# First half of an attention and routed feed-forward kernel: comparisons first, then selection matrix, then normalization

### What is the reference?

```python
xn = layernorm(x)                            # x: (8, 512, 256), no scale or shift
out = x + attention(xn) + ffn(xn)
# attention: 16 heads, 4 key/value heads, rotary, linear position bias, softmax, output projection
# ffn (routed): half of each sequence's 512 rows is chosen
scores = xn @ w_router                       # (8, 512)
top_scores, top_idx = top_k(scores, 256)
selected = xn[top_idx]
h = gelu(selected @ W1 + b1)                 # F = 1024
processed = h @ W2 + b2
ffn = xn.at[top_idx].add(sigmoid(top_scores)[:, None] * processed)
```

### What does the change do?

VectorE compares all four tiles at once right behind the statistics, builds `Gm`, and normalizes only then; the router scores come behind `GT`, and the low part of W1 (in the second step) behind the scores. GpSimd waits for the normalization of `n` before it computes `xl` of `f`. TensorE selects the high part (`select(0, xh)`) ahead of the transposes of `xn`. In the second step GpSimd's residual waits for the low part of W1, and the load of W2 is issued once the second sequence is in.

```diff
@@ SyncE
         for n, w in enumerate(("W1", "W2")):
+            if n == 1:
+                sp.wait_ge(x_in[1], 16)
             sp.dma_start(stage[:, n], dram[w]).then_inc(w_in[n], 16)
@@ GpSimd
             if f is not None:
+                if isinstance(f, int) and f == 1:
+                    pool.wait_ge(w_lo, 1)
                 residual(f, par)
...
             if f is not None and b is not None:
+                if n is not None:
+                    pool.wait_ge(xn_done, TT * (n + 1))
                 low_part(f, par)
@@ VectorE
-                compare(f, par, range(TT) if second else (0,))
+                compare(f, par, range(TT))
             if second:
                 statistics(n, 1 - par)
-            if n is not None and not second:
-                normalize(n, 1 - par)
             if f is not None:
-                if not second:
-                    compare(f, par, range(1, TT))
                 dve.wait_ge(cmp_done, 2 * TT * (f + 1))
...
                 dve.tensor_scalar(wt[:, par], th[:, par], 0.5, 0.5, ALU.mult, ALU.add).then_inc(wt_done, 1)
-            if second:
+            if n is not None:
                 normalize(n, 1 - par)
-                weight_lo(0, W1l, W1h)
-            if n is not None:
-                (router scores of n, four tensor_tensor_reduce)
             if b is not None:
                 for r in range(RT):
                     dve.wait_ge(yh_done, RT * b + r + 1)
...
                     dve.tensor_scalar(GT[:, par, r], bank_row[:], iotac[:, r:r + 1], None,
                                       ALU.is_equal).then_inc(gt_done, 1)
+            if n is not None:
+                (router scores of n, four tensor_tensor_reduce)
+            if second:
+                weight_lo(0, W1l, W1h)
@@ TensorE
+            if f is not None and b is not None:
+                pe.wait_ge(g_done, TT * (f + 1))
+                pe.wait_ge(xh_done, f + 1)
+                pe.wait_ge(sel_done, 2 * f)
+                select(0, xh)
             if n is not None:
                 (transposes of xn)
-            if f is not None and b is not None:
-                pe.wait_ge(g_done, TT * (f + 1))
-                pe.wait_ge(xh_done, f + 1)
-                pe.wait_ge(sel_done, 2 * f)
-                select(0, xh)
```

More of the change, by code:

```diff
@@ L429, in step @@
                                       ALU.is_equal).then_inc(gt_done, 1)
+            if n is not None:
+                dve.wait_ge(xn_done, TT * (n + 1))
+                if isinstance(n, int) and n == 0:
+                    dve.wait_ge(c_in, CONSTANTS)
+                for t in range(TT):
+                    dve.tensor_tensor_reduce(out=prod[:, t], in0=xn[:, 1 - par, t], in1=router[:], scale=1.0, scalar=0.0,
+                                             op0=ALU.mult, op1=ALU.add,
+                                             accum_out=score[:, 1 - par, t:t + 1]).then_inc(score_done, 1)
+            if second:
+                weight_lo(0, W1l, W1h)
             if b is not None:
```

### What did one profiled run look like?

The page is one execution under the profiler, slowest core; times in us unless marked ns, Lnnn a source line. Parts: engine busy times, 40 slices in busy tenths (PEclk is TensorE's granted clock), DMA queues, the critical chain, the costliest instruction groups (busy, mean ns, idle before and its releaser), DMA issues.

```text
span 1172.6 us, 17877 instructions
## 1 busy us (share of the span) xinstructions
PE 1088.3 (93%) x5456; PEld 719.1 (61%) x5456; DVE 849.1 (72%) x1255; ACT 552.8 (47%) x811; POOL 740.2 (63%) x404
## 2 busy tenths in 40 slices
PE   3978996689999999999999999999999999999997
PEld 2978996445465646574656565656565666566454
DVE  7989894667867776778777876776777677867632
ACT  4634552225445444545454545454545454545553
POOL 4355451236767576768675868585858585858674
PEclk9989999679999999999999999999999999999998
DMA  5522312754435543554365436453545364535400
GB/s 193 180 109 72 120 61 73 153 139 104 105 86 138 118 112 87 136 117 113 86 144 117 113 82 147 108 122 83 142 104 126 81 150 102 127 70 127 108 11 18
DMA packets 86427, 128.37 MB, mean 109 GB/s; under 512 B 27498, under 2 KB 45420, under 8 KB 85872
## 3 DMA queue, kind: packets, MB, share of 16 engines
q1 hardware_dynamic: 86384, 127.85, 44.6%
HBM read 22.43 MB, written 16.78 MB: 33 GB/s over the span
## 4 chain that ended last, share of the span: by engine, by line
PE 73%; DVE 5%; issue 2%; SPq 1%; DMA 1%; POOL 1%; ACT 0%; DVEq 0%; POOLq 0%; ACTq 0%
PE a_bank_o L1265 20%; PE a_bank_s L1251 12%; PE a_bank_m L1226 10%; PE a_bank_s L1252 9%; PE a_bank_f L1162 7%; PE a_bank_f L1191 7%; PE a_bank_d L1276 5%; PE a_bank_f L1179 2%; DVE a_straight L1019 2%; DVE a_mx L1042 2%; DVE a_ks L1034 1%; DMA a_swapped<-a_qs 1%; POOL a_psum L858 0%; DVE a_q L998 0%; PE a_bank_m L1201 0%
## 5 line engine op out<-in xcount | busy, mean ns | idle before, releaser
L1042 DVE TENSOR_REDUCE a_mx<-a_bank_m 128x2 f32<-128x1024 f32 x251 | 306.3, 1220 | 214.6 <-PE a_bank_m L1226 213.6
L961 ACT ACTIVATE a_p<-a_bank_s 128x1024 f32<-128x1024 f32 x256 | 262.6, 1026 | 357.7 <-PE a_bank_s L1252 342.7
L858 POOL TENSOR_TENSOR a_psum<-a_psum,a_p 128x1024 f32<-128x1024 f32 x128 | 309.2, 2415 | 23.3 <-ACT a_p L961 17.6
L854 POOL TENSOR_TENSOR a_psum<-a_p 128x1024 f32<-128x1024 f32 x64 | 157.3, 2457 | 248.9 <-PE a_bank_d L1276 130.6
L1265 PE MATMUL a_bank_o<-a_p,a_v 128*64 128x512 f32 x1024 | 252.1, 608 | 0.1
L1251 PE MATMUL a_bank_s<-a_q,a_k 68*128 68x512 f32 x512 | 219.1, 428 | 3.5 <-DVE a_mx L1042 1.6
L1252 PE MATMUL a_bank_s<-a_q,a_k 128*128 128x512 f32 x512 | 203.8, 398 | 0.0
L1226 PE MATMUL a_bank_m<-a_k,a_q 66*128 66x512 f32 x502 | 166.4, 413 | 22.6 <-DVE a_mx L1042 15.6
L1251 PEld LDWEIGHTS a_bank_s<-a_q,a_k 68*128 68x128 f32 x512 | 96.8, 189 | 135.3 <-issue 85.4
L1265 PEld LDWEIGHTS a_bank_o<-a_p,a_v 128*64 128x64 f32 x1024 | 63.7, 137 | 121.1 <-issue 118.0
L1226 PEld LDWEIGHTS a_bank_m<-a_k,a_q 66*128 66x128 f32 x502 | 90.8, 192 | 55.7 <-DVE a_mx L1042 28.6
(11 more groups left out here) (158 smaller groups left out, 1682.8 us busy)
## 6 DMA issues: line engine op xcount, KB each, us to landing
a_q<-a_qs SPq DMA_DIRECT2D x128, 256.0 KB, 4.3
a_swapped<-a_qs SPq DMA_DIRECT2D x128, 128.0 KB, 2.3
a_q<-a_qs SPq DMA_DIRECT2D x128, 128.0 KB, 2.3
a_k<-a_ks SPq DMA_DIRECT2D x96, 128.0 KB, 3.9
kept_xT<-scratch_xt SPq DMA_DIRECT2D x8, 1024.0 KB, 5.0
x<-in_x SPq DMA_DIRECT2D x8, 512.0 KB, 4.0
scratch_xt<-xTh SPq DMA_DIRECT2D x8, 512.0 KB, 4.4
scratch_xt<-xTl SPq DMA_DIRECT2D x8, 512.0 KB, 5.1
```

The lines of the kernel that those rows point to most:

```text
L854: pool.tensor_tensor(psum[:], p[:, 0], p[:, 1], ALU.add).then_inc(psum_done, 1)
L858: pool.tensor_tensor(psum[:], psum[:], p[:, kt], ALU.add).then_inc(psum_done, 1)
L961: act.activation(p[:, kt], bank_s[:], ACT.Exp).then_inc(exp_done, 1)
L1042: dve.tensor_reduce(mx[:, parity, 2 * i:2 * i + 2], bank[:], axis=AX.X, op=ALU.max).then_inc(max_done, 1)
```

### What were the times without the change?

| | us |
|---|---|
| median of the runs | 1174.99 |
| profiled execution, its own time | 1174.46 |
| span of its trace | 1172.6 |
| TensorE matmul busy | 1088.3 (93%) |
| VectorE busy | 849.1 (72%) |
| GpSimd busy | 740.2 (63%) |
| ScalarE busy | 552.8 (47%) |

### What was predicted before the run?

Two full streams, TensorE (18.73 us) and VectorE (18.95) of a 21.20 us step, hand over to each other, most dearly at the ranks. Saving 2.9 us in six steps gives 1175 - 17 = 1158 us, 1152 to 1168 in 8 of 10.

### What happened to the run time?

Change in run time: -1.6%.

The changed kernel takes 1157.1 us against 1175.17 us (medians of four runs each); the ratio is 0.9839, with a 95% interval of 0.9823 to 0.9854. One of the four runs of the changed kernel took 1523.92 us at a mean granted clock of 0.654, in a slow state of the chip, and the ratio is taken without it. The profiled execution took 1157.43 us with a span of 1155.6 us, 17.0 us less than before. The second half of the program was neither changed nor much moved in itself: VectorE's last residual add of the first half ends at 194.36 us before (start 193.48 plus 0.88) and at 176.37 us after (175.49 plus 0.88), 18.0 us earlier, so the whole gain stands there and some 1 us of it is given back behind.

What follows compares the result with a forecast made beforehand.

Steps and rivals of the forecast that it cites:

- TensorE waits for the ranks, because the normalization runs beside gl and three comparison pairs stand behind it: First-half steps: normalization takes 4.46 us beside gl, 1.38 without; ranks come 2.47 us late, TensorE waits 14.9 us in six steps.
- The rank wait, 2.5 us a step, goes: TensorE before the rank transposes: the wait of about 2.5 us a step goes, overlapping with VectorE's saving.
- VectorE saves about 3 us a step, 4.46 minus 1.38: VectorE's stream in a step: normalization behind the comparisons, when gl is nearly done, saves about 3 us, overlapping with the rank wait.
- Gm might run beside the end of gl: VectorE's Gm in a step: named as something against the gain, with no size given.
- The scores right before the residual add are a cost: End of VectorE's step: scores now stand right before the residual add, counted against the gain, with no size of their own.
- A higher clock shrinks TensorE's own 18.73 us: TensorE's busy time in a step: 18.73 us shrinks at a higher clock, so that a step of about 18.3 us fits.
- the 0.9 us that the eight matmuls behind the wait could give: TensorE after the rank wait: eight matmuls take 2.06 us against 1.12 before it; up to 0.9 us regained.
- The start may gain or lose a microsecond: Start of the kernel: the reordered W1 and W2 parts may gain or lose a microsecond.
- The six steps: First half: each step falls 2.9 us, from 21.2 to about 18.3; over six steps 17 us.
- The way in which the time was to end on the other side: VectorE and GpSimd collide at Gm and normalization, late scores delay residual add, start costs 3 us: 1178 us; slower's chance 0.04.

### Why was the prediction right in the sum, and what it misread?

The main cause of the gain is that three moves together take most of VectorE's instructions that work from SBUF, the on-chip memory, out of the time in which GpSimd computes gl and xl; PSUM is the memory that the matmuls write. The moves are: all comparisons ahead of the normalization, xl behind the normalization, and the router scores behind GT. These three alone took the kernel from 1175.8 to 1157.9 us, where the whole change takes 1157.1. With all of the change but the first it took 1178.0 us, with all but the second 1165.7, and with the first two alone 1171.1.

The forecast was 1158 us, by 2.9 us in each of six steps; measured were 1157.1 us. That the sum came so near is in part luck, since terms that were off made up for each other. Point by point:

- **TensorE waits for the ranks, because the normalization runs beside gl and three comparison pairs stand behind it.** Right. Holding gl behind the normalization, with the order as it was, shortened the normalization from 4.46 to 1.39 us, took the wait away and brought the kernel to 1166.0 us.
- **The rank wait, 2.5 us a step, goes.** It went, but that is not what made the time: with the comparisons moved and nothing else the wait was gone too, and the kernel took 1173.0 us. TensorE waited 11.6 us for the normalized rows instead of 14.9 us for the ranks.
- **VectorE saves about 3 us a step, 4.46 minus 1.38.** Mis-sized. Its busy time in a step fell from 18.95 to 17.41 us, by 1.5 us, since Gm took over half of the collision: 3.06 us instead of 1.38, beside the end of gl. The forecast said that Gm might run beside the end of gl, and put no price on it.
- **The scores right before the residual add are a cost.** This is the step that failed: the place is one of the three parts of the cure. Ahead of yl and GT a score instruction stood beside xl and took 2.59 us instead of 0.41, and TensorE waited 13.0 us in all for yl. Moving the scores behind GT took the kernel from 1171.1 to 1157.9 us. The trace of the kernel before had the price: in VectorE's second step a score instruction beside GpSimd's residual took 2.56 us. At the new place the scores cost little: TensorE's wait for the residual add is 1.7 us in the whole first half.
- **A higher clock shrinks TensorE's own 18.73 us.** Right, and larger than said: busy time fell to 17.42 us, 1.3 us a step against the 0.9 us that the eight matmuls behind the wait could give. The granted clock of such a step was 0.92 on average before, between the levels of 1.2 and 2.4 GHz, and 1.00 after. But of the fifth to eighth step every other one had a clock of 1.00 before as well; the one of 100.49 to 120.41 us took 19.92 us with TensorE busy for 17.37, and 17.76 with 17.43 after, so there the gain of 2.2 us is idle time alone.
- **The start may gain or lose a microsecond.** With the whole change, the third step starts 3.1 us earlier, but that hardly lasts: the fourth starts at 47.77 us, and at 48.27 with the three moves alone, where nothing was done to the start. In both kernels GpSimd began gl of the third step at the same time, at 36.27 and 36.24 us. With the start alone the kernel took 1176.4 us: gl began just ahead of the normalization instead of behind it, the normalization took 5.21 us instead of 3.34, and TensorE waited 4.17 us for the ranks of that step instead of 1.06.
- **The six steps.** They gained 15.6 us, not 17, and unevenly: nothing in the third, 4.4 us in the fourth, 11.4 us in the four behind it. The 3.1 us of the start stand in for the gain that the third step didn't make. With the three moves alone and the start as before, the third step took 19.04 us instead of 21.49 and the six steps gained 17.8 us: there the term was right.

The way in which the time was to end on the other side, that the collision only moves to Gm and the normalization, was no idle rival. It is what the new order alone did (1173.0 us, Gm at 5.03 us), and what the order with xl held back did (1171.1 us, a score instruction at 2.59 us).

The Trainium skill, in "SBUF — State Buffer", section "Who interferes with whom", says that VectorE and GpSimd share one pair of ports, that an instruction of VectorE in a two-port mode, or one with two inputs in SBUF beside a GpSimd instruction that reads SBUF, contends for it, and that the one which comes second stands still until the first has ended. The traces agree: the score instruction of 2.59 us ended within 0.3 us of xl's end, Gm and the normalization lengthened only beside gl or xl, and the comparisons, yl and GT, which take their long input from PSUM, took the same 0.75, 0.42 and 1.40 us beside them as elsewhere. GpSimd stood still too where it came second: its residual of the second sequence, begun 0.16 us behind the low part of W1 (2.28 us), which has two inputs in SBUF, took 4.67 us, where that of the first sequence took 2.34.

Left open is what the selection ahead of the transposes and the start edits are worth on top of the three moves: 1157.1 against 1157.9 us is within the intervals. That gl holds the third step of the whole change is read from when gl starts; no run moved gl there.

### What carries over to other kernels?

When two engines get in each other's way over memory, moving one instruction out of the collision can move the next one in, as it did here twice: lay both streams side by side in time, and give the other engine's stretch to the instructions that don't contend, here those that read their long input from PSUM. Hold the off-path engine back with a wait if that is what it takes; one such wait alone was worth 10 us here. And the wait that the profile names is not yet the price: here the rank wait alone, when it went, was replaced by one of 11.6 us for the next tile, since VectorE, which computes both, still lost its time to the collision, with Gm at 5.03 us.

### What did the runs show of the hardware?

- One VectorE instruction pays for a whole GpSimd instruction: a score of 0.41 us took 2.59 us beside an xl of 2.53 us. Four Gm instructions, 1.38 us in all, took 5.03 us beside gl and xl. GpSimd hardly suffers from such short ones: its four gl took 1.32 us each beside the normalization (125 to 131 us of the kernel before), and 1.29 us each in the last step of the changed kernel, where VectorE stands idle beside them. Behind a long one it pays in full: the residual of 2.34 us took 4.67 us when it began just after VectorE's low part of W1, of 2.28 us.
- An earlier start of one engine need not reach the others: with the start alone, TensorE began the third step 3.2 us earlier, VectorE reached its statistics at 32.87 us against 32.82, and by the fourth step TensorE was 3.5 us late. The collision between two other engines is a part of that: TensorE waited 4.17 us for the ranks instead of 1.06.
